# Token blocks: half of the decayed products in 64-key tiles behind the plain ones, half in 32-key pieces, and a predicated copy for the mask

## The chip, the cores and the metric

The kernel runs on one core of a Trainium2 chip. The time is what the device takes for one execution, in microseconds (us), from the first to the last instruction and what lies around them. Engines are named as in the profile: PE is TensorE (PEld its weight loads), DVE is VectorE, ACT is ScalarE, POOL is GpSimd, SP is SyncE, which issues most transfers. An engine's name with a q behind it is its sequencer.

## The reference

Two layers over 2 x 8192 tokens of 512 features, both with a layernorm in front and the input added behind. The first is a gated linear attention with 16 heads of 32 features:

```python
q, k, v = proj(Wq, bq), proj(Wk, bk), proj(Wv, bv)
gate = sigmoid(silu(x @ Wg1 + bg1) @ Wg2 + bg2)
alpha = 0.9 * gate + 0.1
scores = einsum('bhncd,bhnkd->bhnck', qc, kc) / sqrt(D)      # chunks of 64 tokens
intra = einsum('bhnck,bhnke->bhnce', softmax(where(causal, scores, -inf)), vc)
# over all tokens of a sequence, one after another:
inter_t = q_t @ S
S = a_t[..., None] * S + k_t[..., None] * v_t[..., None, :]
out = inter + intra
```

The second is a mixture of 64 experts, 8 for each token, with a shared expert beside it. The change does not touch it, except that two of its small arrays now share memory.

## The kernel before, in words

`phase_tokens` works through 64 blocks of 256 tokens: norm, projections, attention, residual, norm, router and shared expert. `phase_experts` follows and does the routed experts. Each engine has one instruction queue, written out by hand: a `step` function for each engine lists, in order, the pieces of one block, with pieces of the next block and the one after that mixed in. The engines meet by semaphores (events such as `scored` or `a_masked`); a piece begins with its waits.

The attention of a block goes in four units, `u` = 0 to 3: two groups of 128 tokens (`tile`) times two halves of the heads (`half`: two groups `g` of four heads, one head in each of the four 32-row groups `r` of the array). A chunk has C = 64 tokens, `cc` tells the two chunks of a tile apart. For each unit two kinds of 64 x 64 products are made in PSUM, in the two banks of `sa`: the plain scores q k (`intra`, L973), for the softmax, and the decayed products (`inter`, L959), the linear attention inside a chunk, from QD and KD (the queries and keys times running products of alpha; KD lies in the tile RI). The decayed ones are wanted only where the query is later than the key. HC = 32 keys are one piece: the first piece of a chunk goes against all 64 queries, the second against the last 32, so that no product is made where all is masked. `kh` is the piece.

`scores` (PE, L941 to L987) makes the decayed products of row groups 0 and 1, then the plain ones, then, behind a wait for the first part (`a_first`), the decayed ones of row groups 2 and 3, and raises `scored`:

```python
pe.wait_ge(a_masked.sem, t.value(a_masked, u - 1))
apart(pe, pe_apart)
inter((0, 1)).then_inc(a_first.sem, 1)
intra()
pe.wait_ge(a_first.sem, t.value(a_first, u))
apart(pe, pe_apart)
inter((2, 3)).then_inc(scored.sem, 1)
```

In `inter` row group r writes bank r % 2 at partitions 64 cc + 32 kh; in `intra` row group r writes bank r // 2 at partitions 64 (r % 2). `apart` (L133) is a bare semaphore instruction, for the waits in front of it. DVE then adds the causal mask to the plain scores and takes the row maximum (`scores_part`, L1391 and L1393), ACT takes the exponentials (L644), DVE divides by the sums (`softmax_b`, L1408 and L1409), PE transposes the result (`turn_probs`, L996). DVE multiplies the decayed products with a mask that holds sqrt(D) or 0 (`decay_part`, L1400, into AM, which raises `a_masked`; the next unit of `scores` waits for that) and adds the transposed probabilities to them (`weights`, L1419, into WT). PE multiplies WT with V (L1015) and, for what earlier chunks left, the state with QD (L1023), in `outputs`. L858 to L860 are the three passes of every split product of 128 rows (projections, shared expert), L1032 the transposes of the output.

The scale 1/sqrt(D) is put into q when ACT takes it out of PSUM (`q_evac`, with the scaled bias `bq4s`), and taken back out with the mask and in `ktok_evac` (both sqrt(D)).

The order on PE in a block, around the units: unit 0 in front of the transposes of the keys, unit 1 in front of the next block's gate, unit 2 behind the transposes of unit 0's probabilities, unit 3 at the start of the next `step`. On DVE: `scores_part` and `decay_part` of each unit, with the router, the states, the shared expert, the decays (a scan, L1335) and two slow reciprocals (L1347) between them.

Of the kernel before, what the change touches and what calls it, by code (L numbers as in the profile page):

```python
# [26 lines left out]
P = 128  # L27
# [3 lines left out]
C = 64  # L31
# [99 lines left out]
def apart(engine, done):  # L131

    engine.sem_inc(done, 1)  # L133


def phase_tokens(nc, x_rows, Wq, bq, Wk, bk, Wv, bv, Wg1, bg1, Wg2, bg2, router_w, ws_gate_up,
                 ws_down, out_rows, norm_rows, counts_dram, ends_dram):
    ctx = ExitStack()
    with ctx:
        def sb(name, shape, dt=f32):  # L140
            return ctx.enter_context(nc.sbuf_tensor(name, shape, dt))
# [3 lines left out]


        ident = sb("ident", [P, P])
        causal = sb("causal", [P, C])
        decay_mask = sb("decay_mask", [P, P])
        seg_start = sb("seg_start", [P, NS * PAD])  # L150
        upto = sb("upto", [P, TB], bf16)
        neg_half = sb("neg_half", [P, NT])
# [7 lines left out]
        rwT = sb("rwT", [P, KC, 2 * E], f32r)  # L160
        fold_ident = sb("fold_ident", [P, E])
        bq4 = sb("bq4", [P, KC])
        bq4s = sb("bq4s", [P, KC])
        bk4 = sb("bk4", [P, KC])
        bvb = sb("bvb", [P, DIM])
        b1 = sb("b1", [GP, 1])
# [54 lines left out]
        top = sb("top", [P, NT, 8])  # L221
        RP = sb("RP", [P, NT, E])
        M = sb("M", [P, NT, E], bf16)
        PW = sb("PW", [P, NT, E])
        CT = [sb(f"CT{i}", [E, TB], bf16) for i in range(2)]
        ends = sb("ends", [E, NBLK + 1])
        TG = sb("TG", [P, TB])
# [66 lines left out]
        dk_filled = event("dk_filled", 2)  # L294
        r_ready = event("r_ready", 4)
        dk_used = event("dk_used")
        a_first = event("a_first", 4)
        scored = event("scored", 4)
        a_masked = event("a_masked", 4)
        max_ready = event("max_ready", 4)  # L300
# [49 lines left out]
        def bank_of(job):  # L350
            return bank[JOBS[job][0]]
# [97 lines left out]
        def _(pool):  # L449
            links = [0]  # L450

            def link(ins):
                links[0] += 1
                ins.then_inc(pool_chain, 1)
                pool.wait_ge(pool_chain, links[0])
# [22 lines left out]
            link(nc.gpsimd.memset(causal[:, :], 0.0))  # L478
            for h in range(2):
                link(nc.gpsimd.affine_select(out=causal[h * C:(h + 1) * C, :], in_=causal[h * C:(h + 1) * C, :],  # L480
                                             compare_op=ALU.is_ge, fill=NEG, base=0, pattern=[[-1, C]],
                                             channel_multiplier=1))
            link(nc.gpsimd.memset(decay_mask[:, :], math.sqrt(D)))
            for h in range(2):
                link(nc.gpsimd.affine_select(out=decay_mask[h * C:(h + 1) * C, :],
                                             in_=decay_mask[h * C:(h + 1) * C, :], compare_op=ALU.is_gt,
                                             fill=0.0, base=0, pattern=[[0, 2], [1, C]], channel_multiplier=-1))
            link(nc.gpsimd.memset(upto[:, :], 1.0))
            link(nc.gpsimd.affine_select(out=upto[:, 0:P], in_=upto[:, 0:P], compare_op=ALU.is_ge, fill=0.0,
                                         base=0, pattern=[[1, P]], channel_multiplier=-1))  # L490
# [91 lines left out]
        def _(act):  # L582
# [45 lines left out]
            def qk_evac(t, k, filled, ready, dst, bias, scale, names):  # L628
                act.wait_ge(filled.sem, t.value(filled, k))
                for m in (2 * k, 2 * k + 1):  # L630
                    nc.scalar.activation(dst[t.buf][:, m, :], bank_of(names[k])[:, (m % 2) * TB:(m % 2 + 1) * TB],
                                         ACT.Identity, bias=bias[:, m:m + 1], scale=scale).then_inc(ready.sem, 1)

            def ktok_evac(t, k):
                act.wait_ge(ktok_filled.sem, t.value(ktok_filled, k))
                act.wait_ge(dk_filled.sem, t.value(dk_filled, back=1))
                nc.scalar.activation(KTok[:, k, :], bank_of(f"KTok{k}")[:, :], ACT.Copy,
                                     scale=math.sqrt(D)).then_inc(ktok_ready.sem, 1)

            def exp(t, u):  # L640
                b = u % 2
# [65 lines left out]
            def gate2_high():  # L707

                act.wait_ge(small_in, 16 * SMALL_DMAS)
                nc.scalar.activation(wg2[:, :], wg2_f, ACT.Copy).then_inc(w_high, 1)  # L710
                nc.scalar.mul(b1h[:, :], b1[:, :], 0.5).then_inc(biases_scaled, 1)
                nc.scalar.mul(b2h[:, :], b2[:, :], 0.5).then_inc(biases_scaled, 1)
                nc.scalar.mul(bq4s[:, :], bq4[:, :], SCALE).then_inc(biases_scaled, 1)
                act.wait_ge(biases_scaled, 3)

            def q_evac(t, k):

                qk_evac(t, k, q_filled, q_ready, QT, bq4s, SCALE, ("Qa", "Qb"))

            def k_evac(t, k):  # L720
                qk_evac(t, k, k_filled, k_ready, KT, bk4, 1.0, ("Ka", "Kb"))

            def step(t):
                n = t.next()
# [118 lines left out]
        def _(pe):  # L843
# [100 lines left out]
            def scores(t, u):  # L944

                tile, half = divmod(u, 2)
                q, k, qd, kd = QT[t.buf], KT[t.buf], QD, KD

                def inter(rs):

                    for gl in range(2):
                        for cc in range(2):
                            at = (2 * tile + cc) * C
                            for kh in range(2):
                                for r in rs:
                                    rows, g = slice(D * r, D * r + D), 2 * half + gl
                                    part = C * cc + HC * kh
                                    col = A_COLS.start + (2 * (r // 2) + gl) * C
                                    last = nc.tensor.matmul(sa[part:part + HC, r % 2, col + HC * kh:col + C],  # L959
                                                            kd[rows, g, at + HC * kh:at + HC * kh + HC],  # L960
                                                            qd[rows, g, at + HC * kh:at + C], start=True, stop=True)
                    return last

                def intra():

                    for gl in range(2):
                        for cc in range(2):
                            at = (2 * tile + cc) * C
                            for r in range(4):
                                rows, g = slice(D * r, D * r + D), 2 * half + gl  # L970
                                part = C * (r % 2)
                                col = S_COLS.start + (2 * gl + cc) * C
                                nc.tensor.matmul(sa[part:part + C, r // 2, col:col + C], q[rows, g, at:at + C],  # L973
                                                 k[rows, g, at:at + C], start=True, stop=True)

                if u == 0:
                    pe.wait_ge(qd_ready.sem, t.value(qd_ready))
                    pe.wait_ge(kd_ready.sem, t.value(kd_ready))
                if u == 1 and t.next().exists:
                    pe.wait_ge(xl_ready.sem, t.next().value(xl_ready, 0))  # L980
                pe.wait_ge(a_masked.sem, t.value(a_masked, u - 1))
                apart(pe, pe_apart)
                inter((0, 1)).then_inc(a_first.sem, 1)
                intra()
                pe.wait_ge(a_first.sem, t.value(a_first, u))
                apart(pe, pe_apart)
                inter((2, 3)).then_inc(scored.sem, 1)  # L987

            def turn_probs(t, u):
                pe.wait_ge(p_ready.sem, t.value(p_ready, u))  # L990
# [284 lines left out]
        def _(dve):  # L1275
# [106 lines left out]
            def scores_part(t, u):  # L1382

                b = u % 2
                dve.wait_ge(scored.sem, t.value(scored, u))
                if u >= 2:
                    dve.wait_ge(pt_filled.sem, t.value(pt_filled, u - 2))
                else:
                    dve.wait_ge(pt_filled.sem, t.value(pt_filled, back=1))
                mask = causal[:, :].unsqueeze(1).unsqueeze(1).to_broadcast([P, 2, 4, C])  # L1390
                link(v.tensor_tensor(PR[b][:, :, :].rearrange("p (x n) k -> p x n k", x=2),  # L1391
                                     sa[:, :, S_COLS].rearrange("p x (n k) -> p x n k", k=C), mask, ALU.add))
                v.tensor_reduce(MX[b][:, :], PR[b][:, :, :], AX.X, ALU.max, negate=True).then_inc(max_ready.sem, 1)  # L1393

            def decay_part(t, u):

                b = u % 2
                dve.wait_ge(scored.sem, t.value(scored, u))
                later = decay_mask[:, 0:C].unsqueeze(1).unsqueeze(1).to_broadcast([P, 2, 4, C])
                v.tensor_tensor(AM[b][:, :, :].rearrange("p n (x k) -> p x n k", x=2),  # L1400
                                sa[:, :, A_COLS].rearrange("p x (n k) -> p x n k", k=C), later,
                                ALU.mult).then_inc(a_masked.sem, 1)

            def softmax_b(t, u):

# [110 lines left out]
                v.tensor_tensor(X2[:, k, :], bank_of(f"DN{k}")[:, :], X2[:, k, :], ALU.add).then_inc(out_ready.sem, 1)  # L1516


            v.memset(sa[:, :, :], 0.0)
            v.memset(ends[:, :], 0.0)  # L1520
            v.memset(S[:, :, :], 0.0).then_inc(consts_done, 1)
# [646 lines left out]
```

## Time and profile before

| | |
|---|---|
| median of 3 runs | 4226.63 us (4223.79 to 4229.68) |
| the profiled execution | 4226.32 us, span 4224.6 us |
| mean granted clock of TensorE | 0.986 |
| busy: PE, DVE, ACT, POOL | 97%, 83%, 57%, 32% |
| instructions | PE 73868, DVE 7674, ACT 8027, POOL 1266 |

The token blocks end shortly after 3290 us of the span, the experts begin shortly after 3300 us. One block takes some 50 us. Busy time of PE is the union of modelled spans: matmuls overlap, so the distance between the starts of two groups tells more than their durations.

### The profile page before, as it was taken

To read this page: it belongs to the slowest core of one execution; us is meant where nothing else is said; L and a number is where in the kernel's file an instruction comes from. 1 tells how busy PE (TensorE), PEld (TensorE's weight loads), DVE (VectorE), ACT (ScalarE), POOL (GpSimd) and SP (SyncE) were. 2 spreads that over 40 slices of the span, in tenths; PEclk is the share of its full clock that TensorE was granted. 3 is DMA by queue.
4 is the path that set the end of the run, shared out by engine and by line. 5 is a ranking of instruction groups with operands and counts; after the bars stand their busy time and mean duration, and the time that the engine had idled before them with its cause. 6 is when DMAs were issued, how large, how long until landed. Compare 5 with 4: busy or idle time off the path is not lost. (4 is left out here: it accounts for less than half of the span.)

```text
span 4224.6 us, 182108 instructions
## 1 busy us (share of the span) xinstructions
PE 4113.6 (97%) x73868; PEld 3700.4 (88%) x73868; DVE 3527.0 (83%) x7674; ACT 2405.4 (57%) x8027; POOL 1345.3 (32%) x1266
## 2 busy tenths in 40 slices
PE   7999999999999999999999999999999599999998
PEld 6888888888888888888888888888887499999998
DVE  6888888888888888888888888888887688888887
ACT  4555555555555555555555555555554266666665
POOL 2222222222222222222222222222222366666666
PEclk8999999999999999999999999999999799999999
DMA  2111111111111110111110011101110599999997
GB/s 74 35 34 39 35 34 34 40 34 35 39 34 34 34 40 34 34 39 35 34 39 34 34 34 36 39 34 34 40 34 29 179 265 269 266 268 267 270 268 186
DMA packets 195673, 357.23 MB, mean 85 GB/s; under 512 B 17856, under 2 KB 94016, under 8 KB 194992
## 3 DMA queue, kind: packets, MB, share of 16 engines
q1 hardware_dynamic: 161488, 268.55, 18.9%
q0 software_dynamic: 33632, 79.73, 8.4%
q8 instruction: 539, 8.83, 0.9%
q14 instruction: 14, 0.11, 0.0%
HBM read 242.95 MB, written 107.50 MB: 83 GB/s over the span
## 5 line engine op out<-in xcount | busy, mean ns | idle before, releaser
L520 POOL TENSOR_TENSOR RI<-PV,AL 128x512 f32<-128x512 f32 x64 | 78.4, 1225 | 2423.9 <-DVE PV L1347 2423.9
L644 ACT ACTIVATE PR<-PR,MX 128x64 f32<-128x64 f32 x2048 | 680.8, 337 | 0.0
L858 PE MATMUL bank<-XBh,wsguh 128*128 128x256 f32 x1536 | 443.4, 289 | 0.0
L2021 PE MATMUL ebank<-XH,WH 128*128 128x256 f32 x1536 | 431.0, 281 | 6.6 <-DVE XL L2103 6.6
L860 PE MATMUL bank<-XBh,wsgul 128*128 128x256 f32 x1536 | 430.9, 281 | 0.0
L859 PE MATMUL bank<-XBl,wsguh 128*128 128x256 f32 x1536 | 430.6, 280 | 0.0
L2021 PE MATMUL ebank<-XH,WL 128*128 128x256 f32 x1536 | 429.4, 280 | 0.0
L2021 PE MATMUL ebank<-XL,WH 128*128 128x256 f32 x1536 | 429.4, 280 | 0.0
L644 ACT ACTIVATION_READ_ACCUMULATOR PR<-PR,MX 128x1 f32 x2048 | 391.1, 191 | 0.0
L2096 DVE TENSOR_TENSOR WL<-WS,WH 128x768 fp32r<-128x768 f32 (+1 forms) x455 | 370.6, 839 | 16.2
L1958 ACT ACTIVATE WH<-WS 128x768 fp32r<-128x768 f32 (+1 forms) x455 | 325.2, 747 | 27.6 <-DMA WS<-in_L_ffn_w_down_dram 27.6
L858 PE MATMUL bank<-XTh,wkh 128*128 128x256 f32 x1024 | 312.4, 305 | 4.1 <-DVE wkl L1530 2.1
L858 PE MATMUL bank<-XTh,wqh 128*128 128x256 f32 x1024 | 300.6, 294 | 0.0
L858 PEld LDWEIGHTS bank<-XBh,wsguh 128*128 128x128 f32 x1536 | 289.8, 189 | 9.3
L2021 PEld LDWEIGHTS ebank<-XH,WH 128*128 128x128 f32 x1536 | 289.0, 188 | 9.4 <-issue 7.0
L859 PEld LDWEIGHTS bank<-XBl,wsguh 128*128 128x128 f32 x1536 | 290.4, 189 | 0.0
L2021 PEld LDWEIGHTS ebank<-XL,WH 128*128 128x128 f32 x1536 | 288.1, 188 | 2.5
L860 PEld LDWEIGHTS bank<-XBh,wsgul 128*128 128x128 f32 x1536 | 289.5, 188 | 0.0
L859 PE MATMUL bank<-XTl,wkh 128*128 128x256 f32 x1024 | 288.7, 282 | 0.8 <-issue 0.8
L2021 PEld LDWEIGHTS ebank<-XH,WL 128*128 128x128 f32 x1536 | 289.5, 188 | 0.0
L860 PE MATMUL bank<-XTh,wkl 128*128 128x256 f32 x1024 | 288.6, 282 | 0.7 <-issue 0.6
L860 PE MATMUL bank<-XTh,wql 128*128 128x256 f32 x1024 | 288.4, 282 | 0.0
(232 smaller groups left out, 12926.5 us busy)
## 6 DMA issues: line engine op xcount, KB each, us to landing
WS<-in_L_ffn_w_gate_dram SPq DMA_DIRECT2D x65, 768.0 KB, 7.5
WS<-in_L_ffn_w_up_dram SPq DMA_DIRECT2D x65, 768.0 KB, 7.9
WS<-in_L_ffn_w_down_dram SPq DMA_DIRECT2D x65, 768.0 KB, 5.2
norm_rows<-XR SPq DMA_DIRECT2D x64, 576.0 KB, 3.5
X<-in_L_attn_x_dram SPq DMA_DIRECT2D x64, 512.0 KB, 3.7
out_dram<-X SPq DMA_DIRECT2D x64, 512.0 KB, 2.9
CR<-token_counts,count_at POOLq DMA_INDIRECT x136
XG<-norm_rows,row_at POOLq DMA_INDIRECT x132, 6.5
```

What stands on the lines that cost most here:

```text
L520: nc.gpsimd.tensor_tensor(inverse[:, :, 0:half], PV[:, :, :], running[:, :, HC:half:-1], ALU.mult).then_inc(folded.sem, 1)
L644: ins = nc.scalar.activation(PR[b][:, j, :], PR[b][:, j, :], ACT.Exp, bias=MX[b][:, j:j + 1], scale=1.0, accum_out=SU[b][:, j:j + 1])
L858: nc.tensor.matmul(out, sh, mh, start=first, stop=False)
L859: nc.tensor.matmul(out, sh, ml, start=False, stop=False)
L860: return nc.tensor.matmul(out, sl, mh, start=False, stop=last)
L1958: nc.scalar.activation(WH[t.buf][:, cols], WS[t.buf][:, cols], ACT.Copy).then_inc(wh_ready.sem, 1)
L2021: last = nc.tensor.matmul(bank[HID[m]][:, a * CAP:(a + 1) * CAP], w, x[odd][:, c, :], start=(c == 0 and i == 0), stop=(c == KC - 1 and i = ...
L2096: v.tensor_tensor(WL[t.buf][:, cols], WS[t.buf][:, cols], WH[t.buf][:, cols].bitcast(f32), ALU.subtract).then_inc(wl_ready.sem, 1)
```

## The change

In `scores` the decayed products are cut in another way. Row group r takes chunk r % 2 first (`inter(0)`): all 64 keys against all 64 queries in one matmul, at the partitions and in the bank in which `intra` has its products of that row group. Then it takes the other chunk (`inter(1)`, turned), in two pieces of 32 keys as before. The order is plain, unturned, turned; `a_first`, its wait and the bare semaphore instruction in front of it are gone. A unit has 16 plain matmuls as before, and 8 + 16 decayed ones instead of 32. The unturned ones fill their upper triangle's blocks, too, which the mask leaves out.

The mask of the decayed products is now a predicated copy into AM, which is cleared once at the start and otherwise keeps its zeros; no factor is left in it, so q is no longer scaled on its way out of PSUM, KTok neither, and the scale comes in with the causal mask, in one scalar_tensor_tensor. The causal mask is stored four times side by side, the decay mask once instead of twice. PW takes LG's memory.

```diff
-        causal = sb("causal", [P, C])
-        decay_mask = sb("decay_mask", [P, P])
+        causal = sb("causal", [P, 4 * C])
+        decay_mask = sb("decay_mask", [P, C])
...
-        PW = sb("PW", [P, NT, E])
+        PW = LG
...
-                nc.scalar.activation(KTok[:, k, :], bank_of(f"KTok{k}")[:, :], ACT.Copy,
-                                     scale=math.sqrt(D)).then_inc(ktok_ready.sem, 1)
+                nc.scalar.activation(KTok[:, k, :], bank_of(f"KTok{k}")[:, :], ACT.Copy).then_inc(ktok_ready.sem, 1)
...
-                qk_evac(t, k, q_filled, q_ready, QT, bq4s, SCALE, ("Qa", "Qb"))
+                qk_evac(t, k, q_filled, q_ready, QT, bq4, ("Qa", "Qb"))
...
-                def inter(rs):
+                def inter(turned):
 
                     for gl in range(2):
-                        for cc in range(2):
-                            at = (2 * tile + cc) * C
-                            for kh in range(2):
-                                for r in rs:
-                                    rows, g = slice(D * r, D * r + D), 2 * half + gl
-                                    part = C * cc + HC * kh
-                                    col = A_COLS.start + (2 * (r // 2) + gl) * C
-                                    last = nc.tensor.matmul(sa[part:part + HC, r % 2, col + HC * kh:col + C],
-                                                            kd[rows, g, at + HC * kh:at + HC * kh + HC],
-                                                            qd[rows, g, at + HC * kh:at + C], start=True, stop=True)
+                        for kh in range(1 + turned):
+                            for r in range(4):
+                                cc = (r + turned) % 2
+                                rows, g, at = slice(D * r, D * r + D), 2 * half + gl, (2 * tile + cc) * C
+                                keys, first = (HC, HC * kh) if turned else (C, 0)
+                                part = C * cc + first
+                                col = A_COLS.start + (2 * gl + r % 2) * C
+                                last = nc.tensor.matmul(sa[part:part + keys, r // 2, col + first:col + C],
+                                                        kd[rows, g, at + first:at + first + keys],
+                                                        qd[rows, g, at + first:at + C], start=True, stop=True)
                     return last
...
-                inter((0, 1)).then_inc(a_first.sem, 1)
                 intra()
-                pe.wait_ge(a_first.sem, t.value(a_first, u))
-                apart(pe, pe_apart)
-                inter((2, 3)).then_inc(scored.sem, 1)
+                inter(0)
+                inter(1).then_inc(scored.sem, 1)
...
-                mask = causal[:, :].unsqueeze(1).unsqueeze(1).to_broadcast([P, 2, 4, C])
-                link(v.tensor_tensor(PR[b][:, :, :].rearrange("p (x n) k -> p x n k", x=2),
-                                     sa[:, :, S_COLS].rearrange("p x (n k) -> p x n k", k=C), mask, ALU.add))
+                link(v.scalar_tensor_tensor(PR[b][:, :, :].rearrange("p (y n) k -> p y (n k)", y=2), sa[:, :, S_COLS], SCALE,
+                                            causal[:, :].unsqueeze(1).to_broadcast([P, 2, 4 * C]), ALU.mult, ALU.add))
...
-                later = decay_mask[:, 0:C].unsqueeze(1).unsqueeze(1).to_broadcast([P, 2, 4, C])
-                v.tensor_tensor(AM[b][:, :, :].rearrange("p n (x k) -> p x n k", x=2),
-                                sa[:, :, A_COLS].rearrange("p x (n k) -> p x n k", k=C), later,
-                                ALU.mult).then_inc(a_masked.sem, 1)
+                later = decay_mask[:, :].bitcast(mybir.dt.uint32).unsqueeze(1).unsqueeze(1).to_broadcast([P, 2, 4, C])
+                apart(dve, dve_apart)
+                v.copy_predicated(AM[b][:, :, :].rearrange("p (y g) (x k) -> p y (g x) k", y=2, x=2), later,
+                                  sa[:, :, A_COLS].rearrange("p y (n k) -> p y n k", k=C)).then_inc(a_masked.sem, 1)
...
+            for i in range(2):
+                v.memset(AM[i][:, :, :], 0.0)
             v.memset(sa[:, :, :], 0.0)
```

## Rows read from the trace of the kernel before

**Rows 1.** The page: busy time of each engine; granted clock by slice of the span.

```profile
PE 4113.6 (97%) x73868; PEld 3700.4 (88%) x73868; DVE 3527.0 (83%) x7674; ACT 2405.4 (57%) x8027; POOL 1345.3 (32%) x1266
...
PEclk8999999999999999999999999999999799999999
```

**Rows 2.** Stretches: start:end length, busy us (x instructions) of each engine, PEclk, DMA.

```profile
1000.00:2000.00 1000.00, 998.25 (x20964) 886.80 (x20966) 848.41 (x1909) 559.80 (x2136) 227.91 (x200) 1.00 0.11 36
3300.00:4224.00 924.00, 869.01 (x6280) 820.02 (x6280) 770.95 (x1513) 584.17 (x1097) 606.68 (x601) 0.97 0.89 255
```

**Rows 3.** Waits of PE: releaser: us in total, times, longest.

```profile
PE sa L959 <- POOL RI L555: 5.5, 1, 5.5
...
PE ot_pt L996 <- DVE PR L1409: 1.8, 2, 1.6
```

**Rows 4.** Timeline of PE, one unit: start, us, engine, line, operation, operands, count.

```profile
1024.94 0.44 PE L959 MATMUL sa<-QD,RI 32*32 32x64 f32 x32
1025.31 0.69 PE L973 MATMUL sa<-KT,QT 32*64 32x64 f32 x32
1025.94 0.44 PE L959 MATMUL sa<-QD,RI 32*32 32x64 f32 x32
1026.31 0.39 PE L858 MATMUL bank<-XTh,wg1h 128*128 128x256 f32 x1
```

**Rows 5.** Tile sa: duration ns min/median/max, first and last start, forms.

```profile
L959 PE MATMUL sa<-QD,RI x16384: 191/214/312, 49.1 to 3258.4; 32*32 32x32 f32 x124, 32*32 32x64 f32 x76
...
L973 PE MATMUL sa<-KT,QT x8192: 217/217/365, 49.7 to 3258.0; 32*64 32x64 f32 x200
...
L1391 DVE TENSOR_TENSOR PR<-sa,causal x256: 670/690/693, 51.6 to 3258.8; 128x512 f32<-128x512 f32 x128
L1400 DVE TENSOR_TENSOR AM<-sa,decay_mask x256: 678/681/694, 52.9 to 3260.9; 128x512 f32<-128x512 f32 x128
```

**Rows 6.** Timeline of PE, one unit's output products.

```profile
1000.54 0.46 PE L1015 MATMUL ot_pt<-WT,V 64*32 64x64 f32 x32
1000.93 0.47 PE L1023 MATMUL ot_pt<-QD,R 32*32 32x64 f32 x32
1001.33 0.51 PE L858 MATMUL bank<-wvh,XTh 128*128 128x512 f32 x1
```

**Rows 7.** Timeline of PE, transposes and the outputs of unit 2.

```profile
1044.08 0.60 PE L996 MATMUL ot_pt<-ident,PR 128*128 128x128 f32 x4
1044.51 0.60 PE L1032 MATMUL bank<-ident,OTs 128*128 128x128 f32 x4
...
1046.47 0.45 PE L1015 MATMUL ot_pt<-WT,V 64*32 64x64 f32 x32
...
1048.78 0.60 PE L996 MATMUL ot_pt<-ident,PR 128*128 128x128 f32 x4
```

**Rows 8.** Groups of DVE, all of the span: busy us, mean ns, idle before.

```profile
L1335 DVE TENSOR_TENSOR_SCAN AL<-AL,seg_start 128x264 f32<-128x264 f32 x256 | 159.7, 685 | 2.4 <-ACT AL L626 2.4
...
L1512 DVE TENSOR_TENSOR HTl<-WG,HTh 128x256 fp32r<-128x256 f32 x192 | 80.5, 420 | 2.6 <-ACT HTh L670 0.5
L1504 DVE SCALAR_TENSOR_TENSOR WG<-TG,bank 128x256 f32<-128x256 f32 x192 | 80.0, 417 | 14.5 <-ACT TG L687 1.2
...
L1441 DVE TENSOR_SCALAR XR<-X,mv,rs 128x512 f32<-128x512 f32 x128 | 70.0, 547 | 17.9 <-POOL rs L499 14.4
```

**Rows 9.** Line 133, DVE: bare semaphore instructions.

```profile
L133 DVEq EVENT_SEMAPHORE  x386: 21/21/50, 7.0 to 3336.1; - x193
```

**Rows 10.** Timeline of DVE, one block; idle before in brackets.

```profile
1026.52 0.69 DVE L1391 TENSOR_TENSOR PR<-sa,causal 128x512 f32<-128x512 f32 x1 [1.36 <-PE sa L959]
...
1042.88 0.69 DVE L1409 TENSOR_TENSOR PR<-PR,RU 128x512 f32<-128x512 f32 x1
...
1045.00 0.68 DVE L1419 TENSOR_TENSOR WT<-ot_pt,AM 128x512 f32<-128x512 f32 x1
...
1047.13 1.75 DVE L1347 RECIPROCAL PV<-PV 128x256 f32<-128x256 f32 x1
1049.47 0.69 DVE L1419 TENSOR_TENSOR WT<-ot_pt,AM 128x512 f32<-128x512 f32 x1 [0.59 <-DVE PV L1347]
```

**Rows 11.** Stretches: the same block, from unit 1's scores on.

```profile
1026.52:1049.47 22.95, 22.95 (x513) 20.17 (x513) 21.70 (x45) 17.61 (x80) 0.00 (x0) 1.00 0.13 48
```

**Rows 12.** Timeline of DVE, the first six us.

```profile
1.10 0.91 DVE L1519 MEMSET sa<- 128x1024 f32 x1 [1.10 <-PEq L2158]
...
5.66 1.29 DVE L1303 BATCH_NORM_STATS2 st<-X 128x6 f32<-128x512 f32 x2 [3.40 <-DMA X<-in_L_attn_x_dram]
```

**Rows 13.** Timeline of POOL, its first wait behind the constants.

```profile
33.28 1.95 POOL L520 TENSOR_TENSOR RI<-PV,AL 128x512 f32<-128x512 f32 x1 [19.76 <-DVE PV L1347]
```

More of the change, by code:

```diff
@@ L162, in phase_tokens @@
         bq4 = sb("bq4", [P, KC])
-        bq4s = sb("bq4s", [P, KC])
         bk4 = sb("bk4", [P, KC])
@@ L296, in phase_tokens @@
         dk_used = event("dk_used")
-        a_first = event("a_first", 4)
         scored = event("scored", 4)
@@ L480, in _ @@
                 link(nc.gpsimd.affine_select(out=causal[h * C:(h + 1) * C, :], in_=causal[h * C:(h + 1) * C, :],
-                                             compare_op=ALU.is_ge, fill=NEG, base=0, pattern=[[-1, C]],
+                                             compare_op=ALU.is_ge, fill=NEG, base=0, pattern=[[0, 4], [-1, C]],
                                              channel_multiplier=1))
-            link(nc.gpsimd.memset(decay_mask[:, :], math.sqrt(D)))
+            link(nc.gpsimd.memset(decay_mask[:, :], 1.0))
             for h in range(2):
@@ L486, in _ @@
                                              in_=decay_mask[h * C:(h + 1) * C, :], compare_op=ALU.is_gt,
-                                             fill=0.0, base=0, pattern=[[0, 2], [1, C]], channel_multiplier=-1))
+                                             fill=0.0, base=0, pattern=[[1, C]], channel_multiplier=-1))
             link(nc.gpsimd.memset(upto[:, :], 1.0))
@@ L626, in alpha, with qk_evac @@
                 nc.scalar.activation(kept, kept, ACT.Copy, bias=0.55, scale=0.45).then_inc(al_ready.sem, 1)
-            def qk_evac(t, k, filled, ready, dst, bias, scale, names):
+            def qk_evac(t, k, filled, ready, dst, bias, names):
                 act.wait_ge(filled.sem, t.value(filled, k))
@@ L631, in qk_evac @@
                     nc.scalar.activation(dst[t.buf][:, m, :], bank_of(names[k])[:, (m % 2) * TB:(m % 2 + 1) * TB],
-                                         ACT.Identity, bias=bias[:, m:m + 1], scale=scale).then_inc(ready.sem, 1)
+                                         ACT.Identity, bias=bias[:, m:m + 1], scale=1.0).then_inc(ready.sem, 1)
             def ktok_evac(t, k):
@@ L712, in gate2_high @@
                 nc.scalar.mul(b2h[:, :], b2[:, :], 0.5).then_inc(biases_scaled, 1)
-                nc.scalar.mul(bq4s[:, :], bq4[:, :], SCALE).then_inc(biases_scaled, 1)
-                act.wait_ge(biases_scaled, 3)
+                act.wait_ge(biases_scaled, 2)
             def q_evac(t, k):
-                qk_evac(t, k, q_filled, q_ready, QT, bq4s, SCALE, ("Qa", "Qb"))
+                qk_evac(t, k, q_filled, q_ready, QT, bq4, ("Qa", "Qb"))
             def k_evac(t, k):
-                qk_evac(t, k, k_filled, k_ready, KT, bk4, 1.0, ("Ka", "Kb"))
+                qk_evac(t, k, k_filled, k_ready, KT, bk4, ("Ka", "Kb"))
             def step(t):
```

## The prediction

> **What bounds the kernel now.** I read the page first: TensorE is busy for 97% of the span, VectorE for 83%, and the granted clock is at its upper level (2.4 GHz) in nearly every slice [rows 1]. A matmul's busy time is modelled, so the next view is by stretches: from 1000 to 2000 us, twenty token blocks, TensorE has 998 of 1000 us at clock 1.00 while VectorE has 848; from 3300 us on the experts run, which the change does not touch [rows 2]. The third view is the list of waits: the longest that TensorE spends on one of the score units is 5.5 us, once, and the longest on a softmax 1.6 us, of two [rows 3]. Over 64 blocks that is nothing. So in the token phase the program order of TensorE sets the time: what shortens its queue shortens the run, until another engine becomes late.
>
> **What a score unit costs TensorE.** There are 64 blocks of 4 units, 256 in all. The timeline of one unit has 32 records of decayed products (16 matmuls, each in two passes), 32 of plain ones, 32 of decayed ones again; they start at 1024.94, 1025.31 and 1025.94, and the next work at 1026.31 [rows 4]. So the groups cost 0.37, 0.63 and 0.37 us, 1.37 together. Of a group's 0.44 us the last record's own duration, 0.214 [rows 5], is not start-to-start time: 0.44 - 0.214 = 0.226 us from first start to last. The other 0.144 of the 0.37 is a pause. For the plain group, 0.69 - 0.217 = 0.473 and a pause of 0.63 - 0.473 = 0.16. Neither pause holds a wait: no semaphore stands between the first group and the second. The output products have the same pause between two groups with no wait between them: 0.39 between starts, of which 0.46 - 0.21 = 0.25 is starts, and the rest, 0.14, pause [rows 6]. What changes at each of these places is the tile of the array, 32x32, 32x64 or 64x32. Where line, operands and bank change but the tile does not, there is none: four 128x128 transposes of L996 start 0.43 us ahead of four of L1032, 0.108 each, which is the pace within the group too, since 0.60 - 3 x 0.108 leaves 0.276 for the last one itself [rows 7].
>
> **The change on TensorE.** Gone are two groups of 0.37 = 0.74 us. Half of the decayed products, 8 matmuls, now have 64 keys, so a 32x64 tile, and stand right behind the plain ones, in the same tiles (row group r, partitions 64(r%2)); the same tile can't do both at once, so they are added in full, at the plain group's pace: 16 records x 0.473/32 = 0.237 us, and no pause in front. The other half, turned to the other 64 partitions, keeps 32-key pieces: 16 matmuls, 32 records, eight tiles with 64 moving columns in half and 32 in the other half, as in the group of now, so 0.37 with its pause. The bounds of that term are this and 0.40, the pitch of the 32x32 output products, which spread over four row groups as the new pieces do, but with 64 columns each [rows 6]; I take 0.37, because the columns are those of the old group. So 0.74 - 0.237 - 0.37 = 0.133 us a unit, and 256 x 0.133 = 34.1 us. The dropped semaphore saves nothing of its own: the pause behind the plain group is that of the tile change, of the same size as in front of it, where there is no wait.
>
> **The change on VectorE.** Two operations change form, four times a block each. (1) Score and mask become one scalar_tensor_tensor with the scale. A scalar_tensor_tensor of 256 columns from PSUM takes 417 ns, a tensor_tensor of the same size 420 [rows 8]: nothing. (2) The masked product becomes a predicated copy. The trace has none. Its streams are those of the tensor_tensor it replaces (512 columns from PSUM, a mask from SBUF, 512 written), which takes 681 ns [rows 5]. From below the nearest row is the one-input tensor_scalar, 547 ns; from above the scan, 685 ns for 264 columns, which is 685 x 512/264 = 1.33 us [rows 8]. I take 0.68, as the nearest in operands and memory. The sequencer's semaphore instruction ahead of it takes 21 to 50 ns [rows 9], runs ahead of the datapath and waits for something that the score mask, earlier in the queue, has already waited for; at worst it belongs to the predicated copy's price, 0.05 us. Behind it on VectorE wait the weights (L1419) and, through a_masked, TensorE's next score unit.
>
> Whether VectorE then still keeps up is a matter of slack. Before 1026.52 it idles 1.36 us for the scores of unit 1 [rows 10], and from there to 1049.47 it is busy for 21.70 of 22.95 us [rows 11]. The 0.59 idle at the end of that is TensorE's: the row names a reciprocal, but that one is over at 1047.13 + 1.75 = 1048.88, and the transposes that L1419 adds up start at 1048.78 and take 0.60 [rows 7, 10]. From the start of the stretch TensorE gains two units, 0.27 us, by its end. The normalised probabilities of unit 2 end at 1042.88 + 0.69 = 1043.57 and their transposes start at 1044.08, slack 0.51; the combined weights of unit 2 end at 1045.68 and are used from 1046.47, slack 0.79 [rows 7, 10]. Less 0.27 that leaves 0.24 and 0.52; the idle 0.59 becomes 0.32. All stay positive, so the gain on TensorE arrives whole. Let d be the extra time of a predicated copy: two of them stand before the first point and three before the second, so TensorE starts to wait at 2d = 0.24, d = 0.12.
>
> **Edits at nothing.** Two memsets of 512 columns go ahead of VectorE's first block, some 0.46 us each by the 0.91 of 1024 columns; VectorE then waits 3.40 us for the first tokens [rows 12], which hides them, and without that cover they would cost 0.9 us once. POOL builds a mask of 256 columns instead of 64 and one of 64 instead of 128, before it idles 19.76 us for VectorE [rows 13]. ScalarE's evacuations keep their size, one small multiplication less before the first block. PW taking LG's memory adds no wait: the router's exponential, LG's only reader, has ended before PW is written. No DMA is moved.
>
> **Sum.** The profiled execution took 4226.32 us, 0.3 below the median of the three runs; 4226.6 - 34.1 = 4192.5 us, 0.8% faster.
>
> **Rivals.** (a) The predicated copy is dear. Place: VectorE's stretch from unit 1 to unit 3. The extra wait per block is 3d - 0.52 (or 2d - 0.24) against 4 x 0.133 = 0.53 gained, so it decides at d of about 0.35, a copy of 1.03 us. At the scan's pace, d = 0.65: 1.43 lost, 0.90 a block net, x 63 = 57 us, 4284: slower. Against it: the streams are those of a tensor_tensor, and only the scan, which feeds its result back, and the reciprocals are slow in this trace. Between d = 0.12 and 0.35 part of the gain is left, 4193 to 4227.
>
> (b) Row groups that share a bank take turns. The old order kept row groups 0 and 1 in different banks and set a semaphore before 2 and 3; the new turned pieces have rows 0 and 1 in one bank and 2 and 3 in the other. Were they to run one after another, the starts of the turned group would double to 0.45, + 0.226 x 256 = 58 us, so 4250: slower. Against it: the plain products already have rows 0 and 1 in one bank; and the 32x32 output products have all four row groups of a chunk in one bank, yet their 32 records of 64 columns start within 0.47 - 0.214 = 0.256 us [rows 6], close to the 0.226 of the old group, whose rows are in different banks and half of whose records have 32 columns. Taking turns would show as twice that. The Trainium skill, TensorEngine Tiling (Array Packing), section Restrictions and Gotchas, states the rule: different row tiles cannot access the same PSUM bank simultaneously. By that rule the sum would be the 4250 of this rival; the output products' row speaks against it as a matter of time.
>
> (c) The pause stays, because it belongs to the new set of products and not to the tile. Then the change doesn't do what it says: 0.74 - (0.15 + 0.237) - 0.37 = -0.02 a unit, 4 us slower, 4231, not distinguishable. The transposes of rows 7 speak against it, though theirs is another tile.
>
> **How the numbers follow.** Two runs of this kernel can be told apart from about 0.2%, 8.5 us. The forecast has 0.80; (a) 0.07 for the dear copy and 0.06 for the part between; (b) 0.03; (c) 0.04. The forecast's own range: from 4186 (the fastest of the three runs of before lies 2.8 below their median; twice that, for the spread and for rare long gaps, is 4187, taken down to 4186) to 4200 (turned group at 0.40: 0.03 x 256 = 8). I widen it to 4210, which takes in d up to about 0.2 (2 x 0.2 - 0.24 = 0.16 x 63 = 10). Left out are the dear copy, both other rivals and the upper part of the middle case, some 0.17. Faster by over 0.2%: 0.84 (forecast, and most of the middle case); within: 0.06; slower: 0.10.
>
> **What would show it.** Right: a unit has 48 records of 32x64 tiles in a row, about 0.71 us from first to last start, then 32 of 32x32; two pauses instead of three; 1.23 us a unit; 20,480 score records instead of 24,576; TensorE still near 998 of 1000 us; the predicated copy near 0.68. Wrong: a gap within the 48 records (c); a turned group of 0.45 or more (b); a predicated copy of 0.8 us or more, and TensorE waiting for the normalised probabilities or the weights of unit 2 (a).

## The result, and the profile after

The changed kernel takes 4179.27 us (median of 4 runs, 4176.90 to 4181.53) against 4227.88 for the kernel before beside it (4 runs): ratio 0.9884, 95% interval 0.9872 to 0.9897, 48.6 us less. The prediction had 34.1 us less and a range that began at 4186, so the kernel is faster than that range. A second series of the same kernel gave 4182.27 against 4229.12, ratio 0.9885 (0.987 to 0.990), 46.9 us less. The sign came out as forecast, and so did the shape of a unit on TensorE; the size did not, and part of the gain came from places for which the prediction had no term.

The page after; these lines answer to [rows 1]. TensorE has 4,096 matmul records fewer, 69,772, its share is still 97%, VectorE's has gone from 83% to 84%:

```profile
PE 4068.8 (97%) x69772; PEld 3684.4 (88%) x69772; DVE 3523.4 (84%) x7676; ACT 2401.8 (58%) x8026; POOL 1345.3 (32%) x1266
...
PEclk9999999999999999999999999999999799999999
...
q8 instruction: 506, 8.29, 0.8%
```

Stretches of the span (length, then busy time and instructions of PE, PEld, DVE, ACT and POOL, granted clock, DMA share, GB/s), as in [rows 2]: the token phase is TensorE's as it was, 998.62 of 1000 us.

```profile
1000.00:2000.00 1000.00, 998.62 (x19927) 894.49 (x19925) 857.17 (x1933) 565.72 (x2165) 227.63 (x200) 1.00 0.11 36
```

The timeline of one unit on TensorE, against [rows 4]:

```profile
1014.88 0.69 PE L969 MATMUL sa<-KT,QT 32*64 32x64 f32 x32
1015.40 0.77 PE L955 MATMUL sa<-QD,RI 32*64 32x64 f32 x48
1016.10 0.63 PE L889 MATMUL bank<-sg,wg 128*128 128x256 f32 x3
```

The view merges neighbours of one line: the 48 records of L955 are 16 unturned ones of 64 keys, then 32 turned ones of 32 keys. The unit is 1016.10 - 1014.88 = 1.22 us, where it was 1.37. From the single records of the trace, from 1000 to 2000 us, medians of 80 units, first to last start of a group and then the distance to the next group's first:

```
before   decayed 0.225 + 0.144, plain 0.477 + 0.147, decayed 0.225 + 0.144             = 1.362
after    plain 0.476 + 0.039, unturned 0.195 + 0.147, turned 0.212 + 0.144            = 1.213
```

That is 0.149 a unit by these rounded medians; 0.1485 is used below, 38.0 us for 256. The instructions that touch `sa` (duration: least, median, most; then first and last start, and the forms), against [rows 5]:

```profile
L955 PE MATMUL sa<-QD,RI x12288: 190/215/310, 50.4 to 3210.7; 32*32 32x32 f32 x78, 32*64 32x64 f32 x67, 32*32 32x64 f32 x54
L969 PE MATMUL sa<-KT,QT x8192: 216/217/365, 49.5 to 3210.1; 32*64 32x64 f32 x200
...
L1384 DVE SCALAR_TENSOR_TENSOR PR<-sa,causal x256: 669/682/694, 51.8 to 3211.0; 128x512 f32<-128x512 f32 x128
L1394 DVE COPY_PREDICATED AM<-decay_mask,sa x256: 716/737/767, 53.1 to 3213.2; 128x512 f32<-128x512 uint32 x128
```

The predicated copy takes 737 ns, the fused scale and mask 682. The timeline of VectorE at the end of the same block, against the last two of [rows 10]; the bracket is idle time before:

```profile
1029.53 1.75 DVE L1341 RECIPROCAL PV<-PV 128x256 f32<-128x256 f32 x1
1031.54 0.69 DVE L1412 TENSOR_TENSOR WT<-ot_pt,AM 128x512 f32<-128x512 f32 x1 [0.27 <-DVE PV L1341]
```

The idle that was 0.59 is 0.27: VectorE lost slack and is not late.

Where the profiled span's 4224.6 - 4175.2 = 49.4 us went: 41.8 between the same places of the first and the last block, of which the units of 62 steps are 62 x 4 x 0.1485 = 36.8; 3.9 in the first block and 3.7 in the last, of which their units are 0.6 each; experts and end about 0. In the second profile (span 4181.5, 43.1 less) the parts are 38.5, 3.9 and 1.8, and the experts and the end take 1.1 more. The units are the same in both; what comes on top varies.

### The profile page after: what moved, and what is told of

Same layout as the page of the kernel before. It is cut to its first block and busy times, and to the rows that moved or that the text cites. A ratio compares the mean times of both kernels' runs of the same rounds, so it can differ in the third digit from the quotient of the medians.

```text
span 4175.2 us, 173884 instructions
## 1 busy us (share of the span) xinstructions
PE 4068.8 (97%) x69772; PEld 3684.4 (88%) x69772; DVE 3523.4 (84%) x7676; ACT 2401.8 (58%) x8026; POOL 1345.3 (32%) x1266
## 5 line engine op out<-in xcount | busy, mean ns | idle before, releaser
L855 PE MATMUL bank<-XTl,wqh 128*128 128x256 f32 x1024 | 289.0, 282 | 0.0
```

What stands on the lines that cost most here:

```text
L855: nc.tensor.matmul(out, sh, ml, start=False, stop=False)
```

## The experiments

Nine edited kernels and the changed one again ran, in three groups, each beside the kernel before. "Long pauses" below are counted in the single records, over 59 steady blocks: a distance between two starts of TensorE that is more than 60 ns above the median of the same place in the other blocks, and its excess over that median, summed. The kernel before has 51 of them, 14.8 us together; the changed kernel 18, 4.3 us.

**VectorE's part alone.** The kernel before with the new masks, the fused scale, the predicated copy, the memsets and the unscaled evacuations, and its own order of products.

```diff
-  v.tensor_tensor(AM[b]..., sa[:, :, A_COLS]..., later, ALU.mult)
+  v.copy_predicated(AM[b]..., later, sa[:, :, A_COLS]...)     # and the masks that go with it
```

> The kernel before with the new masks alone (predicated copy, scale with the causal mask, larger mask, cleared AM); the score products as before. Theory (TensorE's queue sets the token phase): a unit keeps 1.36 us, ratio to before 0.998 to 1.002, the predicated copy 0.74 us as in the changed kernel. Rival (part of the 48 us came from VectorE's or ScalarE's forms): ratio 0.996 or less.

Measured: 4231.89 us, ratio 1.0005 (0.9995 to 1.0015). The predicated copy has a median of 739 ns there, and a unit on TensorE keeps 1.362 us. These forms alone bring nothing; the gain needs the new products on TensorE.

**A wait at the change of tile.** The changed kernel with the semaphore back, between the unturned and the turned half.

```diff
                 intra()
-                inter(0)
+                inter(0).then_inc(a_first.sem, 1)
+                pe.wait_ge(a_first.sem, t.value(a_first, u))
+                apart(pe, pe_apart)
                 inter(1).then_inc(scored.sem, 1)
```

> The changed kernel with the wait put back, between the 64-key and the 32-key decayed products, where the tile changes. Theory (the pause of the tile change covers the wait): a unit stays at 1.21 us, 4179 plus or minus 4, ratio 0.987 to 0.990. Rival (the dropped semaphore was worth something): the pause of 0.147 grows by the semaphore's way, 0.05 to 0.1 us, 13 to 26 us more, ratio 0.991 to 0.995.

Measured: 4237.10 us, ratio 1.0021 (1.0011 to 1.0031). Both missed: the wait costs all of the gain and some more. One unit on TensorE:

```profile
1015.30 0.69 PE L970 MATMUL sa<-KT,QT 32*64 32x64 f32 x32
1015.82 0.41 PE L956 MATMUL sa<-QD,RI 32*64 32x64 f32 x16
1016.41 0.43 PE L956 MATMUL sa<-QD,RI 32*32 32x64 f32 x32 [0.18 <-PE sa L956]
1016.76 1.09 PE L916 MATMUL bank<-ident,RI 128*128 128x128 f32 x8
```

The turned group starts 1016.41 - 1015.82 = 0.59 after the unturned one, not 0.195 + 0.147 = 0.34; from the last unturned start it is 0.397 instead of 0.147. The bracket names the wait: the matmul's own 0.217 and the 0.18 of idle time behind it make the 0.397. By the units that is 0.25 x 256 = 64 us; some 58 were measured against the changed kernel (1.0021 - 0.9884 of 4230), and the long pauses are 0.9 us, where the changed kernel's were 4.3.

**The same wait where the tile does not change.** It stands between the plain and the unturned products.

```diff
-                intra()
+                intra().then_inc(a_first.sem, 1)
+                pe.wait_ge(a_first.sem, t.value(a_first, u))
+                apart(pe, pe_apart)
                 inter(0)
```

> The changed kernel with a wait between the plain products and the 64-key decayed ones, which use the same tiles. Theory (there is no pause there, 0.039 us from the last plain start to the first decayed one, and a wait would have to sit out the last matmul, 0.217, and the semaphore's way): the distance grows to 0.25 to 0.30 us, 256 x 0.23 = 59 us, 4238, ratio 1.002. Rival (a wait costs no more than a tile change, 0.147): 28 us, 4207, ratio 0.995.

Measured: 4281.07 us, ratio 1.0126 (1.0109 to 1.0143), beyond what was expected for the theory as well. The distance goes from 0.039 to 0.397, and the 48 records behind it take 0.602 from first to last instead of 0.553, as the unturned group has 0.243 instead of 0.195: 0.41 x 256 = 104 us, where some 100 were measured against the changed kernel (1.0126 - 0.9884 of 4230). A wait on the matmul just issued costs the same 0.397 in both places; what differs is what it replaces.

**Without the 64-key tile.** The changed kernel with the unturned half in 32-key pieces too, ahead of the plain products, and the old wait behind them.

```diff
-                        for kh in range(1 + turned):
+                        for kh in range(2):
...
-                                keys, first = (HC, HC * kh) if turned else (C, 0)
+                                keys, first = HC, HC * kh
...
-                intra()
-                inter(0)
+                inter(0).then_inc(a_first.sem, 1)
+                intra()
+                pe.wait_ge(a_first.sem, t.value(a_first, u))
+                apart(pe, pe_apart)
                 inter(1).then_inc(scored.sem, 1)
```

> The changed kernel with all decayed products in 32-key pieces, the first half in front of the plain ones and the second behind, with the old wait; rows, banks, order of the matmuls and masks as in the changed kernel. It undoes the 64-key tile alone. Theory (the gain is the tile change that is gone): three pauses again, a unit 0.212 + 0.144 + 0.477 + 0.147 + 0.212 + 0.144 = 1.336 us, 31 us over the changed kernel, 4211, ratio 0.996; the rest of the difference to before is the order within the pieces, 2 x 0.014 a unit, 7 us, and the gaps in the supply of instructions. Rival (the gain comes from fewer records: 96 a unit again, as before): ratio 1.000.

Measured: 4225.69 us, ratio 0.999 (0.998 to 1.000). Its units are 0.212 + 0.144, 0.477 + 0.147, 0.212 + 0.144 = 1.336, as the theory had them, but the time is not its 4211: it is what the rival gave, 1.000. Against the changed kernel it is some 45 us (0.999 - 0.9884 of 4230), of which the units are 0.123 x 256 = 31 and the long pauses 12.6. So both are at work: the tile in the units, and the number of records in the pauses. Of the 0.1485 a unit 0.123 hangs on the 64-key half and the rest on the shorter groups. The pause with the wait behind the plain group is 0.147, and the changed kernel's change from 32x64 to 32x32 tiles, with no wait, is 0.147 too: in its old place, with the plain products between, the semaphore cost nothing. The groups of 0.212 are 0.026 a unit better than those of 0.225, 6.7 us; its long pauses are 16.9 us.

**Order of the pieces.** In the changed kernel, light pieces first; in the kernel before, heavy pieces first.

```diff
-                        for kh in range(1 + turned):
+                        for kh in reversed(range(1 + turned)):
```

> The changed kernel with the turned group's pieces issued in the other order, second half of the keys (32 columns) ahead of the first half (64 columns). Theory: the turned group is 0.212 us from first to last start instead of the predicted 0.226 because its 64-column pieces are issued first; here it takes 0.23 to 0.24, so 0.02 to 0.027 x 256 = 5 to 7 us more than the changed kernel, 0.989 to 0.991 of the one before. Rival: the order of pieces is nothing and the group stays at 0.212, 0.987 to 0.989.

```diff
-                        for cc in range(2):
-                            at = (2 * tile + cc) * C
-                            for kh in range(2):
+                        for kh in range(2):
+                            for cc in range(2):
+                                at = (2 * tile + cc) * C
```

> The kernel before with one thing changed: in both its groups of decayed products the four 64-column pieces of a pair of heads are issued ahead of the four 32-column ones, as in the changed kernel, instead of two and two by turns. Theory: each group falls from 0.225 to 0.212 us between its first and last start, all pauses and the semaphore stay, so a unit takes 1.336 instead of 1.362 and the run 256 x 0.026 = 6.7 us less, 0.9985, give or take 4 us of long pauses. Rival (0.212 belongs to row groups 0 to 3 standing in one group, or to the two banks being split by row pairs): the groups stay at 0.225 and the time at 1.000.

Measured: light first 4185.17 us, 2.9 more than the changed kernel in the same group of runs, ratio 0.9896 (0.9881 to 0.9911); its turned group takes 0.239 instead of 0.212, 6.9 us, as expected, while the time rose by less than the expected 5 to 7; it had only 2.3 us of long pauses in its profile, where the changed kernel beside it had 9.0. Heavy first in the old kernel: 4219.17 against 4224.62, ratio 0.9984 (0.9975 to 0.9993), 5.5 us; both groups 0.212. One unit of each; the 48 of the first take 0.80 where the changed kernel's took 0.77, and each group of the second 0.43 where [rows 4] have 0.44.

```profile
1016.06 0.69 PE L969 MATMUL sa<-KT,QT 32*64 32x64 f32 x32
1016.57 0.80 PE L955 MATMUL sa<-QD,RI 32*64 32x64 f32 x48
1017.30 0.74 PE L889 MATMUL bank<-sg,wg 128*128 128x256 f32 x4
```

```profile
1020.67 0.43 PE L959 MATMUL sa<-QD,RI 32*32 32x64 f32 x32
1021.03 0.69 PE L973 MATMUL sa<-KT,QT 32*64 32x64 f32 x32
1021.65 0.43 PE L959 MATMUL sa<-QD,RI 32*32 32x64 f32 x32
```

So the order of the pieces sets the length of a turned group, and neither the banks nor the row groups do.

**64 keys on both sides.** The turned half in 64 keys as well; the tile then stays, and a semaphore has to stand in for the change of tile.

```diff
-                        for kh in range(1 + turned):
+                        for kh in range(1):
...
-                                keys, first = (HC, HC * kh) if turned else (C, 0)
+                                keys, first = C, 0
...
-                inter(0)
+                inter(0).then_inc(a_first.sem, 1)
+                pe.wait_ge(a_first.sem, t.value(a_first, u))
+                apart(pe, pe_apart)
```

> The changed kernel with the turned half in 64 keys too (16 records instead of 32), and a semaphore between the two halves, since the tile no longer changes there and two tiles would write the same partitions of a bank. Theory: a wait on a matmul just issued costs 0.397 us from its start to the next one's, as measured in the same tile, where the change of tile costs 0.147; so 0.71 + 0.397 + 0.19 to 0.23 + 0.144 = 1.44 to 1.48 us a unit against 1.213, 58 to 68 us more than the changed kernel, 1.002 to 1.005 of the one before. Rival (16 records fewer outweigh the wait because the sequencer runs ahead and the wait overlaps the 48 products): 0.71 + 0.147 + 0.2 + 0.144 = 1.20 us or less, 0.988 or less.

Measured: 4246.33 us against 4224.62, ratio 1.0046 (1.0030 to 1.0061). The time is the theory's (1.002 to 1.005); the unit is 1.497, above its 1.44 to 1.48, because the 16 records behind the wait take 0.243 from first to last, as they did behind the wait in the same tile. The turned group's 16 records start 0.59 after the 16 before them, as in the first experiment with a wait:

```profile
1018.13 0.69 PE L970 MATMUL sa<-KT,QT 32*64 32x64 f32 x32
1018.65 0.41 PE L956 MATMUL sa<-QD,RI 32*64 32x64 f32 x16
1019.24 0.46 PE L956 MATMUL sa<-QD,RI 32*64 32x64 f32 x16 [0.18 <-PE sa L956]
1019.63 1.09 PE L916 MATMUL bank<-ident,RI 128*128 128x128 f32 x8
```

So the 32-key pieces behind are cheaper than 64 keys and a wait: the change of tile costs 0.147 us where the wait costs 0.397. No run has 64 keys on both sides and no wait, so whether the halves would collide there is not shown.

**The long pauses.** First the kernel before, shifted by 64 instructions.

```diff
+            for _ in range(64):
+                apart(pe, pe_apart)
             pe.wait_ge(ident_made, 1)
```

> The kernel before with 64 bare semaphore instructions at the head of TensorE's program. Theory (supply of instructions): the long pauses stand where a 16 KB block of the program ends, 256 instructions or about 126 matmul records apart (places 317 and 443 of the fifth block), so they move 32 records towards the head of the step: 285 and 411 in the fifth block; units stay at 1.36 us and the time within 6 us of the kernel before. Rival (the pauses belong to particular operations, a semaphore or a bank): they stay at places 317 and 443.

Measured: 4238.01 us, ratio 1.0021 (1.0012 to 1.0030), 8.9 us more and not within 6; 4.1 of them lie ahead of the first unit. Its profile has 69 long pauses, 20.5 us. They moved, though the place named in the expectation was wrong. In the kernel before, the series stands in blocks 5k at place 442 + k (443 in block 5, 444 in block 10). From a block to the next the same boundary comes 76 places later (519 in block 6); pauses lie 126 places apart. So in blocks 5k + 2 it would be at 442 + k + 152 - 126 = 468 + k, and less the 32 records of the shift at 436 + k. The shifted kernel has them at 438 in block 12, 439 in 17, 441 in 27, 442 in 32, 443 in 37; block 5 has none at 411. The rival's 317 and 443 in block 5 are gone.

The traces also show when the instructions came. They hold each transfer of the instruction queue q8, all of 16,384 bytes: 539 before and 506 after, 33 fewer for 8,192 fewer matmuls and weight loads and 256 fewer bare semaphore instructions, and 33 x 256 is 8,448. In the kernel before, all 30 pauses of over 0.2 us, 14.7 us together from the second block's first scores to the last block's, stand on one even grid of places, 125.73 records apart, and at each of them TensorE goes on 1.19 to 1.61 us after a transfer has landed. The other 491 places of the grid are passed later after a landing, 3.46 us in the median, and none sooner than 1.1. The next transfer starts some 0.8 us after such a place is passed and takes 1.0. Ahead of a pause the 126 records took 3.2 us, elsewhere 5.3 (medians): a dense stretch outruns the transfer. In the shifted kernel 27 of 27 such pauses stand on the grid, which lies 31.5 records earlier, and in the changed kernel 9 of 11 and, run again, 18 of 18.

One pause of the kernel before, on TensorE, and one of the shifted kernel; both split a score group at no boundary of its own, and the bracket names no engine or data transfer that was waited for ("issue"):

```profile
3056.37 0.35 PE L959 MATMUL sa<-QD,RI 32*32 32x64 f32 x17
3057.94 0.33 PE L959 MATMUL sa<-QD,RI 32*32 32x64 f32 x15 [1.22 <-issue]
3058.20 0.39 PE L858 MATMUL bank<-XTh,wkh 128*128 128x256 f32 x1
```

```profile
740.58 0.43 PE L959 MATMUL sa<-QD,RI 32*32 32x64 f32 x27
742.21 0.25 PE L959 MATMUL sa<-QD,RI 32*32 32x64 f32 x5 [1.20 <-issue]
742.39 0.39 PE L858 MATMUL bank<-XTh,wkh 128*128 128x256 f32 x1
```

Then the kernel before with 16 records fewer in a unit, by leaving products out:

```diff
-                            for kh in range(2):
+                            for kh in range(1 + (rs[0] > 0)):
```

> The kernel before with the second key half left out of its first group of decayed products (8 matmuls, 16 records of a unit's 96 fewer, as many as the changed kernel has; those scores are stale). The group's heavy tiles keep their columns, so its first-to-last start time falls only from 0.225 to some 0.20, and the three pauses and the semaphore stay: units of about 1.335 us, 256 x 0.027 = 7 us less. Theory (the changed kernel's fewer instructions take away long pauses): the long pauses fall from 15 us to 4 to 7 as in the changed kernel, so the time is 15 to 18 us less, 0.996. Rival (the long pauses went with something else in the new form): they stay near 15 us and the time is 7 us less, 0.998.

Measured: 4208.81 us, ratio 0.9947 (0.9933 to 0.9960), 20.3 us less. The group of 16 records takes 0.212, so the units account for 0.013 x 256 = 3.4 us; the long pauses are 15, 2.6 us together, 12.2 less. The pauses fell as the theory had it and not as the rival did, the time by more than its 15 to 18 us; some 5 us more than both parts are not accounted for. The kernels with a wait say the same of the pauses: TensorE is slower there, and with 80 records in a unit they are 6 and 9 (0.9 and 3.3 us), with 64 there is none.

**The changed kernel again.**

> The changed kernel once more, unedited, for a second profile and more times. Theory: of the 49.4 us between the first two profiled spans, 38.0 are the units (1.362 to 1.213 us from start to start, x 256) and return here to 0.3 us; the long pauses of TensorE at single instructions (over 60 ns above the median of the same place in other blocks; 14.8 us in 51 before, 4.3 in 18 after) return at about 4 us and at the same places of the program; the 3.9 us of the first block and 3.7 of the last come from how long TensorE stood at its lower clock there and need not return. So 0.987 to 0.990 of the kernel before. Rival: the first and last block are part of the gain and return to 1 us each.

Measured: 4182.27 us, ratio 0.9885 (0.9870 to 0.9900). Units 1.213. Long pauses 36, 9.0 us, not the 4 that were expected, many at the same places as in the first profile (300 in block 19, 404 in block 26, 269 in block 34, 299 in block 36). So the changed kernel saves 6 to 10.5 us of them. The first block's 3.9 us came back to the hundredth: there the theory was wrong and its rival right. The last block kept half, 1.8 of 3.7.

The first block's scores begin near 50 us. Stretch of 50 to 60 us, first the kernel before, then the changed one; the third number from the right is the granted clock:

```profile
50.00:60.00 10.00, 8.94 (x272) 7.51 (x268) 4.03 (x9) 5.65 (x18) 0.00 (x0) 0.50 0.01 3
```

```profile
50.00:60.00 10.00, 7.27 (x300) 6.25 (x293) 5.27 (x12) 6.26 (x22) 0.09 (x1) 0.84 0.01 3
```

TensorE stands at its lower level (1.2 of 2.4 GHz) for all of these 10 us before and for a third of them after, behind a stretch in which it waits (busy 4.55 of the 10 us ahead of it before, 4.50 after). From the first scores to the same place behind the first block, the kernel before and the three others with its groups of 0.225 take 61.8 to 62.2 us, and the three profiles with the new units 58.04, 58.04 and 58.33; the two kernels with only the shorter groups take 59.6 and 58.9, the three with the dear wait 60.4 to 61.7. No run here takes the clock apart from the units.

## Why the predicted gain came out low

- **What bounds it: held.** TensorE's order, before and after; VectorE's part alone changes nothing (1.0005).
- **The 64-key half, 0.237 behind the plain products without a pause: held.** The 48 records take 0.710 from first to last, and 0.473 + 0.237 is 0.710. A step of 0.039 stands between the two groups where the pitch is 0.015; no pause of the 0.144 kind, so rival (c) is out.
- **The turned group at 0.37, "because the columns are those of the old group", bounds 0.37 to 0.40: this term failed.** It is 0.212 + 0.144 = 0.356, outside its bounds. The columns are the same, their order is not: all four 64-column pieces come first. That is 0.014 x 256 = 3.6 us, and with the rounding of the 0.01 us rows the 34.1 becomes 38.0. With 38.0 alone the forecast would be 4188.6, still within its range. The bound below it should have been open, as no row excluded a shorter group.
- **Taking turns in a bank, rival (b): out.** Doubled starts would be 0.45; the group takes 0.212, as long as the groups whose row groups lie in different banks, once their heavy pieces come first too. The Trainium skill, TensorEngine Tiling (Array Packing), section Restrictions and Gotchas, says that different row tiles cannot access the same PSUM bank simultaneously; as a statement on time, the measurement decides against it here.
- **The dropped semaphore at nothing: held where it stood, and told only half.** The pause is 0.147 with it and 0.147 without. What was not said is that the new order could not have paid for it: with a wait there the gain is gone (1.0021).
- **The predicated copy at 0.68, bounds 0.547 to 1.33: 0.737.** So d = 0.055, under the 0.12 at which TensorE would wait. The last idle of VectorE's block was forecast at 0.32 and is 0.27.
- **No term for what is irregular: this step failed, and it is the larger miss.** The text set "rare long gaps" into the spread of the range alone and gave the sum nothing for them. They were 14.8 us of the profile and hang on how many records stand close together: 4.3, 9.0 and, light first, 2.3 with 80 in a unit, 2.6 when products were left out of the old order, 0.9 and 3.3 with 80 and a wait. In the steady blocks much of that is given back by differences of under 60 ns, which grew by some 0.13 us a block, 8 us, at no place in particular; their cause is open. Net, the steady blocks gave 5.0 and 1.7 us beyond their units. The first block gave 3.3 beyond its units, at a granted clock of 0.84 instead of 0.50 from 50 to 60 us, a stretch that the text did not look at; no run shows how much of the 3.3 is the clock. The last one gave 3.1 and 1.2, and its cause is open.

So in the two profiles 38.0 us are the units and 11.4 and 5.1 the rest; 46.9 to 48.6 us between the medians leave 9 to 11 for it. The lower end of the range, 4186, was set by the spread of three runs and had room for neither kind of error.

## What to carry to other kernels

Where small matmuls set the time, count groups by changes of tile and by the order of their pieces, heavy ones first, and put a wait only where other matmuls stand between it and what it waits for: 0.147 us with them, 0.397 without. A change of tile between two groups cost 0.147 here, a wait in its place 0.397. Before calling pauses noise, sum them by place in the program: those that moved with the position in the program here shrank when instructions went.

## What the runs showed of the hardware

- A wait on a matmul just issued costs 0.397 us from its start to the next one's, with or without a change of tile; a bare change of tile 0.144 to 0.147; neither, 0.039 between two groups of the same tile.
- Eight 32 x 32 tiles with 64 and 32 columns take 0.212, 0.225 or 0.239 us for their 32 starts: heavy first, two by turns, light first.
- The predicated copy of 512 columns from PSUM takes 737 ns, 55 more than a scalar_tensor_tensor of that size (682).
- In dense stretches of small matmuls TensorE stops for up to 1.4 us (1.7 in the shifted kernel), at places 126 records apart that follow the position in the program, and goes on 1.19 to 1.61 us after a 16,384-byte transfer of the instruction queue has landed. The Trainium skill, Runtime: NRT & Kernel Launch, section Instruction fetch mechanics, says that an engine's program is fetched in blocks of 16 KiB, 256 instructions, and that the cost of crossing such a boundary is mostly hidden. The distance agrees: 126 records are 126 matmuls and 126 weight loads, 252 of 256 with a few semaphores among them; and q8's transfers have that size. Hidden they are not in these stretches, by the pauses above. Place, shift, count and time of landing all point to late blocks; no run moved a block's arrival by itself.
